# Gate products in three rounded terms, with the weights' low parts kept in DRAM

## The chip, the cores and the metric

The kernel runs on one core of one Trainium2 chip. The metric is the time of one execution on the device in microseconds (us), the median of several runs. Engines are called by name: TensorE (PE, with its weight loads as PEld), VectorE (DVE), ScalarE (ACT), GpSimd (POOL) and SyncE (SP), which issues most of the DMAs.

## What is computed

For 16 batches of 512 tokens with 256 features, a transformer layer (causal self attention with 16 heads, cross attention to 64 context rows, a feed-forward layer with 1024 hidden features) and behind it a gated update, whose inputs are the layer's output and a routed mix of the context:

```python
tok = input_tokens @ W_proj + b_proj
attn = softmax(einsum('bnd,bsd->bns', prev_states, tok) / sqrt(D))
routed = einsum('bns,bsd->bnd', attn, tok)
ps_n = _ln(prev_states, g_state, beta_state)
in_n = _ln(routed, g_input, beta_input)
concat = concatenate([ps_n, in_n], axis=-1)
u = sigmoid(concat @ W_u + b_u)
r = sigmoid(concat @ W_r + b_r)
reset_in = concatenate([r * ps_n, in_n], axis=-1)
cand = tanh(reset_in @ W_n + b_n)
new_state = (1.0 - u) * prev_states + u * cand
return _ln(new_state, g_out, beta_out)
```

`prev_states` is the layer's output for the 512 tokens of a batch. Each of `W_u`, `W_r` and `W_n` is 512 x 256, so each gate has, for the two halves of its output features, two products with the state's 256 features and two with the input's, every one 128 x 128 by 128 x 512.

## The kernel before

The work of a batch is cut into stages: N (load and first norm), P (queries, keys, values and the row maxima of the scores), A (self attention), B (the rest of the layer and the gates) and F (last norm and output). A software pipeline runs them for different batches in one turn: in a turn of the loop, B works on one batch, A on the next, P on the one after and N on the one after that, while F ends the batch before. Phases `fillx`, `fill0`, `fill1` and `fill2` start the pipeline, `loop` has 13 turns, `drain0` to `drain2` empty it. 16 gate stages run in all: one in `fill2`, 13 in the loop, one each in `drain0` and `drain1`.

The order of the steps within a turn is written out by hand in the string `ORDER`, one word a step (`Bra.0` is step 0 of `ra` in stage B). Each engine runs, in that order, the part that it has in a step; between engines there are only semaphores. TensorE's results go to rings of PSUM tiles (three `bank`, one `acc`, two `wide`); a step that reuses a tile waits until the last reader of its old content is done, so the order also sets these waits.

The steps that the prediction speaks of: `xT`, `route`, `tok`, `routeT`, `routed` make the routed tokens. `psnT` turns the normed state (TensorE transposes, ScalarE writes features with gain and bias into `psnT`), `innT` the normed routed tokens (into `hT`). `ra` and `rb` are the state and the input half of the reset gate's products, `u` the update gate, `n` the candidate. They are `gate(...)` in TensorE's part, plain f32 products. ScalarE takes tanh of each, and VectorE's `reset` forms the reset state in `t_r`. `Pmax.17` to `Pmax.21` are units of P's score maxima, which fill TensorE's time while the chain of norms runs. `Pnegm` turns the maxima, from where four small DMAs put them into the queries' tile for the next turn's `Ast.0`. `bias_a`, `bias_b` and `bias_c` add a bias row on GpSimd; `hide` masks scores there; `..._rstd` is the root of a norm there, `..._norm` its application on VectorE.

The feed-forward layer already works with rounded parts (type `f32r`): a high part, the value rounded, and a low part, what the rounding left. Its products are high by high, low weights by high features, and high weights by low features. `gT_hi` and `gT_lo` hold its hidden features in parts; the probabilities of self attention lie in the place of `gT_hi`, and the queries and results of cross attention in that of `gT_lo`.

Of the kernel before, what the change touches and what calls it, by code (L numbers as in the profile page):

```python
# [5 lines left out]
def build(nc, x, ctx_768, l0_wqkv, l0_wproj_sa, l0_bproj_sa, l0_g1, l0_b1, l0_wq_ca, l0_wkv_ca, l0_wproj_ca,  # L6
# [37 lines left out]
    with es:  # L44
# [21 lines left out]
        w_u = sb("w_u", [P, 2 * NF, D])  # L66
        w_r = sb("w_r", [P, 2 * NF, D])
        w_n = sb("w_n", [P, 2 * NF, D])
# [40 lines left out]
        hT = sb("hT", [P, NF, T])  # L109
# [19 lines left out]
        gT_hi, probs = sb_over("gT_hi", [P, NFF, T], f32r, "probs", [P, 2, HG, T], f32)  # L129
        turned, packed = weighed_sb[:, 0], weighed_sb[:, 1]  # L130
# [23 lines left out]
        ff_f32 = gates[:, :, :, :].rearrange("p (w k) f t -> p w (k f t)", w=2)  # L154
        xT, t_r, t_u, cand = (gates[:, k, :, :] for k in range(4))
# [5 lines left out]
        d_k = nc.dram_tensor("d_k", [2, D, T], f32, kind="Internal").ap()  # L161

# [41 lines left out]
        def maxes(lo, hi):  # L204
# [24 lines left out]
            + steps_of("Pstack0") + attend(8, 16) + maxes(0, 2) + attend(16, 18) + steps_of("Pstack1 Aprepare.1 Pv.0 Pv.1") + maxes(2, NMAX)  # L229
# [40 lines left out]
        for name, per in [  # L270
# [16 lines left out]
            ("gelu_done", NFF), ("gelu_hi", NFF), ("gelu_lo", NFF), ("x3_done", NT),  # L287
            ("rmax_done", 1), ("rbias_done", 1), ("rexp_done", NT), ("rtotal_done", 1), ("rden_done", 1),
            ("routeT_done", 1), ("routed_done", NT), ("tr_done", NF), ("tu_done", NF), ("rp_done", NF),
            ("cand_done", NF), ("diff_done", NF), ("step_done", NF), ("new_done", NF), ("new_out", 2), ("gained", NT),  # L290
            ("y_done", NT),
        ]:
            sem(name, per)
# [1096 lines left out]
```

## Time and profile before

| | us |
|---|---|
| median of 3 runs | 2273.91 (2273.3 to 2274.01) |
| the profiled execution | 2272.39 |
| its span, first to last instruction | 2270.6 |
| TensorE busy | 2111.8 (93% of the span) |
| VectorE busy | 1433.7 (63%) |
| ScalarE busy | 991.0 (44%) |
| GpSimd busy | 512.9 (23%) |

Busy times are unions of the instructions' spans. The ends of matrix products are modelled, and neighbouring products overlap in the records, so a start says more than a duration. A plain f32 product leaves two records, an `f32r` product one. "Granted clock" is the share of TensorE's full clock that it had; 1.00 is 2.4 GHz and 0.50 is 1.2 GHz. Of the chain of work that ended last, 81% of the span lies on TensorE.

### The profile page before, as it was taken

Reading aid. Unit: us, or ns where it says so; the run is one execution under the profiler, and the core shown is the slowest. Engines: PE = TensorE matmul, PEld = TensorE weight load, DVE = VectorE, ACT = ScalarE, POOL = GpSimd, SP = SyncE. Lnnn points to the kernel's source line nnn. Section 1 sums busy time; section 2 is a strip of 40 time slices with the busy share of each in tenths; the row PEclk is TensorE's granted clock in tenths of the full one; section 3 lists DMA queues with packets and bytes.
Section 4 is the critical chain, followed back from the end, with each engine's and each line's share of the span. In section 5 each row is a group of like instructions: output and inputs, shape, how many; then the busy total and the mean of one; then the engine's idle time right before and its main releaser. Section 6 shows DMA issues by size and latency. Waiting matters only on the chain.

```text
span 2270.6 us, 33143 instructions
## 1 busy us (share of the span) xinstructions
PE 2111.8 (93%) x12897; PEld 1276.3 (56%) x12897; DVE 1433.7 (63%) x2828; ACT 991.0 (44%) x1555; POOL 512.9 (23%) x719
## 2 busy tenths in 40 slices
PE   4789999999999999999999999999999999999996
PEld 2345647556565755646565564656556475656563
DVE  4375757666675767667576666757666675755443
ACT  1325354452535445254544525454453545445232
POOL 1112131321412132131212213121221412123111
PEclk8669999999999999999999999999999999999998
DMA  6413021030301103031120302112030210200000
GB/s 179 136 31 100 13 75 50 13 103 13 101 21 66 55 18 103 13 95 28 54 62 22 103 13 90 33 49 67 22 103 13 85 37 31 75 13 10 10 10 10
DMA packets 82459, 120.47 MB, mean 53 GB/s; under 512 B 15360, under 2 KB 38080, under 8 KB 82304
## 3 DMA queue, kind: packets, MB, share of 16 engines
q1 hardware_dynamic: 80000, 109.96, 16.1%
q0 software_dynamic: 2304, 8.39, 1.1%
q8 instruction: 103, 1.69, 0.3%
q14 instruction: 52, 0.43, 0.1%
HBM read 75.32 MB, written 41.94 MB: 52 GB/s over the span
## 4 chain that ended last, share of the span: by engine, by line
PE 81%; DVE 10%; ACT 4%; issue 2%; POOL 1%; SPq 1%; DMA 1%; DVEq 0%; ACTq 0%; POOLq 0%
PE bank L1324 11%; PE bank L1084 8%; PE acc L1205 6%; PE bank L1257 6%; PE bank L1244 5%; PE wide L1146 5%; PE wide L1193 5%; PE bank L1072 4%; PE bank L1272 3%; PE wide L1216 3%; PE bank L1167 3%; PE bank L1276 3%; PE bank L1262 3%; PE bank L1273 3%; PE bank L1093 2%
## 5 line engine op out<-in xcount | busy, mean ns | idle before, releaser
L742 ACT ACTIVATE probs<-wide 128x1024 f32<-128x1024 f32 (+2 forms) x384 | 321.3, 882 | 258.8 <-PE wide L1193 211.5
L907 DVE TENSOR_REDUCE negm<-wide 128x2 f32<-128x768 f32 (+3 forms) x352 | 381.6, 1119 | 45.8 <-PE wide L1154 43.7
L619 POOL TENSOR_TENSOR rstd<-ve,neg_half 128x4 f32<-128x4 f32 x96 | 97.5, 1016 | 1064.6 <-DVE ve L864 1064.6
L650 POOL TENSOR_SCALAR_AFFINE_SELECT probs<-probs 128x512 f32<-128x512 f32 x256 | 166.3, 652 | 627.9 <-ACT probs L742 627.3
L1146 PE MATMUL wide<-k_st,q_st 48*128 48x128 f32 (+3 forms) x1024 | 184.4, 406 | 25.4 <-DVE negm L907 12.5
L1205 PE MATMUL acc<-probs,v_sa 128*32 128x512 f32 (+3 forms) x2048 | 187.8, 449 | 2.9 <-POOL probs L650 2.8
L1193 PE MATMUL wide<-q_st,k_st 50*128 50x512 f32 (+3 forms) x1024 | 169.8, 378 | 19.9 <-ACT probs L742 11.4
L1193 PEld LDWEIGHTS wide<-q_st,k_st 50*128 50x128 f32 x1024 | 96.3, 189 | 121.1 <-ACT probs L742 50.7
L889 DVE TENSOR_TENSOR parts<-bank,parts 128x512 fp32r<-128x512 f32 x64 | 44.2, 692 | 173.5 <-ACT parts L693 171.3
L1272 PE MATMUL bank<-wff_hi,gT_hi 128*128 128x256 f32 x512 | 149.2, 291 | 0.0
L1146 PEld LDWEIGHTS wide<-k_st,q_st 48*128 48x128 f32 x1024 | 95.8, 198 | 93.7 <-issue 54.9
L1273 PE MATMUL bank<-wff_lo,gT_hi 128*128 128x256 f32 x512 | 142.9, 279 | 0.0
L1276 PE MATMUL bank<-wff_hi,gT_lo 128*128 128x256 f32 x512 | 142.9, 279 | 0.0
L1084 PE MATMUL bank<-hT_a,wqkv 128*128 128x512 f32 x256 | 122.5, 623 | 2.8 <-ACT hT_a L672 2.8
L760 ACT ACTIVATE hT_a<-bank,bff 128x512 f32<-128x512 f32 x128 | 88.3, 690 | 73.9 <-PE bank L1262 64.3
L1023 DVE TENSOR_TENSOR gT_lo<-hT_a,gT_hi 128x512 fp32r<-128x512 f32 x128 | 88.2, 689 | 47.6 <-ACT gT_hi L762 47.5
L1154 PE MATMUL wide<-mask_bf,halves_bf 64*128 64x128 bf16 (+3 forms) x1408 | 117.5, 238 | 0.0
L774 ACT ACTIVATE gates<-bank 128x512 f32<-128x512 f32 x32 | 17.4, 595 | 212.4 <-PE bank L1072 212.4
L1257 PE MATMUL bank<-h_parts,wff_hi 128*128 128x512 f32 x256 | 109.1, 426 | 1.0 <-ACT h_parts L681 1.0
L914 DVE TENSOR_REDUCE negm<-bank 128x8 f32<-128x512 f32 x128 | 82.5, 686 | 40.6 <-PE bank L1167 40.6
L992 DVE TENSOR_TENSOR gates<-gates 128x512 f32<-128x512 f32 x32 | 22.2, 692 | 133.5 <-ACT gates L807 133.5
L1257 PE MATMUL bank<-h_parts,wff_lo 128*128 128x512 f32 x256 | 101.3, 396 | 0.0
(166 smaller groups left out, 4225.1 us busy)
## 6 DMA issues: line engine op xcount, KB each, us to landing
q_st<-d_q SPq DMA_DIRECT2D x192, 128.0 KB, 3.1
k_st<-d_k SPq DMA_DIRECT2D x192, 128.0 KB, 3.4
d_q<-parts SPq DMA_DIRECT2D x64, 256.0 KB, 2.6
d_k<-parts SPq DMA_DIRECT2D x64, 256.0 KB, 2.0
x_ln<-in_x_dram SPq DMA_DIRECT2D x16, 512.0 KB, 3.9
xs<-in_x_dram SPq DMA_DIRECT2D x16, 512.0 KB, 3.9
out_dram<-gates POOLq DMA_DIRECT2D x16, 512.0 KB, 3.5
gates<-in_L_xattn_Wff_dram SPq DMA_DIRECT2D x2, 1024.0 KB, 6.7
```

Of the source, the lines that this page charges most:

```text
L650: pool.affine_select(out=block, in_=block, compare_op=ALU.is_ge, fill=0.0, base=0, pattern=[[0, HG], [1, P]], channel_multiplier=-1).then_ ...
L742: act.activation(heads.rearrange("p (r i) t -> p r i t", i=2), ps[:, :, 0:len(pairs) * w].rearrange("p i (r t) -> p r i t", t=w), ACT.Exp, ...
L907: dve.tensor_reduce(negm[:, qb, h:h + 2 * per].rearrange("p (m e) -> p e m", e=2), ps[:, :, 0:per * w].rearrange("p a (h w) -> p a h w", w ...
L1084: last = pe.matmul(ps[:, :], w[:, kt, at + f * P:at + f * P + P], rhs[:, kt, :], start=(kt == 0), stop=(kt == NF - 1))
L1146: pe.matmul(ps[:, e, at:at + w], q_st[64 * e:64 * e + SA_K, m, qb * P:qb * P + P], k_st[64 * e:64 * e + SA_K, m, 0:w], start=(i < 2), stop ...
L1193: last = pe.matmul(ps[:, i, at * w:at * w + w], k_st[64 * i:64 * i + SA_KM, m, kb * P:kb * P + P], q_st[64 * i:64 * i + SA_KM, m, kb * P:T ...
L1205: last = pe.matmul(ps[j * QW:j * QW + QW, kb * P:T], v_sa[:, kb, (HG * g + j) * (DH + 1):(HG * g + j) * (DH + 1) + QW], probs[:, st % 2, j ...
L1257: pe.matmul(ps[:, :], w[:, kt, cols_f], h3_hi[:, kt, :], start=first, stop=False)
L1272: pe.matmul(ps[:, 0:D], gT_hi[:, f, tokens], wff2_hi[:, f, :], start=(f == 0), stop=False)
L1273: pe.matmul(ps[:, 0:D], gT_hi[:, f, tokens], wff2_lo[:, f, :], start=False, stop=False)
L1276: last = pe.matmul(ps[:, 0:D], gT_lo[:, f, tokens], wff2_hi[:, f, :], start=False, stop=(f == NFF - 1))
L1324: last = pe.matmul(ps[:, :], w[:, kt, f * P:f * P + P], rhs[:, kt % NF, :], start=(starts and kt == kts[0]), stop=(ends and kt == kts[-1]))
```

## The change

Every gate product becomes three `f32r` products: high weights by high features, low weights by high features, high weights by low features. For that

- in `fill1` a new step `split_gates` splits the three gates' weights: ScalarE writes rounded copies, GpSimd subtracts them from the weights, SyncE stores the low parts in DRAM (`d_w`), and ScalarE writes the high parts over the weights;
- in each turn a new step `gates_lows` loads the three low parts, 512 KB each, into the first six of the eight tiles of `gT_hi`, as soon as the feed-forward's residual (`x3_done`) is complete; the last two take the high part of the reset state;
- `psnT` and `innT` write two versions each on ScalarE (rounded and full), and new steps `psn_low` and `inn_low` on VectorE subtract them into `gT_lo`;
- `reset` on VectorE forms the reset state rounded, in full, and its low part: three operations a half instead of one;
- `ra` needs only the state's parts, `rb` adds the input's; `rb.0` does the high products of the first half alone, and `rb.1` those of the second and then the low products of both;
- the string `ORDER` is written anew.

The core of the diff:

```diff
+        w_lo = [gT_hi[:, 2 * k:2 * k + 2, :].rearrange("p a (c n) -> p (a c) n", n=D) for k in range(3)]
+        rp_hi = gT_hi[:, 6:8, :]
+        psn_hi, psn_lo, inn_hi, inn_lo = (gT_lo[:, 2 * k:2 * k + 2, :] for k in range(4))
...
+            def gates_lows(b, _):
+                if now.phase == "fill2":
+                    sp.wait_ge(gates_out, 48)
+                sp.wait_ge(S["x3_done"], n("x3_done", b, NT))
+                for k in range(3):
+                    sp.dma_start(w_lo[k].bitcast(f32), d_w[k]).then_inc(S[f"w_lo_in{k}"], 16)
...
+            def gates_low(b, _):
+                for k, (w, _hi) in enumerate(GATES):
+                    pool.wait_ge(gates_hi, k + 1)
+                    pool.tensor_tensor(first_lo[k], w[:, :, :], first_hi[k].bitcast(f32), ALU.subtract)\
+                        .then_inc(gates_lo, 1)
...
+            def turned_parts(use, dst, dst_hi, name, gain, bias):
+                def step(b, _):
+                    for f in range(NF):
+                        ps = full(act, now, (use, f))
+                        for to, done in ((dst_hi, f"{name}_hi_done"), (dst, f"{name}_done")):
+                            act.activation(to[:, f, :], ps[:, :], ACT.Identity, scale=col(gain, f), bias=col(bias, f))\
+                               .then_inc(S[done], 1)
+                return step
...
+            def gates_high(b, _):
+                act.wait_ge(prepared, N_PREPARED)
+                for k, (w, _hi) in enumerate(GATES):
+                    act.activation(first_hi[k], w[:, :, :], ACT.Copy).then_inc(gates_hi, 1)
+                for k, (_w, hi) in enumerate(GATES):
+                    act.wait_ge(gates_lo, k + 1)
+                    act.activation(hi[:, :, :], first_hi[k].bitcast(f32), ACT.Copy).then_inc(gates_hi, 1)
...
                 dve.wait_ge(S["tr_done"], n("tr_done", b, f + 1))
+                dve.scalar_tensor_tensor(out=rp_hi[:, f, :], in0=t_r[:, f, :], scalar=1.0, in1=psnT[:, f, :],
+                                         op0=ALU.add, op1=ALU.mult).then_inc(S["rp_hi_done"], 1)
+                dve.wait_ge(S["rp_hi_done"], n("rp_hi_done", b, f + 1))
                 dve.scalar_tensor_tensor(out=t_r[:, f, :], in0=t_r[:, f, :], scalar=1.0, in1=psnT[:, f, :],
                                          op0=ALU.add, op1=ALU.mult).then_inc(S["rp_done"], 1)
+                dve.wait_ge(S["rp_done"], n("rp_done", b, f + 1))
+                dve.tensor_tensor(rp_lo[:, f, :], t_r[:, f, :], rp_hi[:, f, :].bitcast(f32), ALU.subtract)\
+                   .then_inc(S["rp_lo_done"], 1)
...
+            STATE, INPUT, RESET = ("psn", psn_hi, psn_lo, 0), ("inn", inn_hi, inn_lo, NF), ("rp", rp_hi, rp_lo, 0)
+            def by_high(b, ps, k, part, f, first, start):
+                name, hi, _, row = part
+                for kt in range(NF):
+                    if first:
+                        pe.wait_ge(S[f"{name}_hi_done"], n(f"{name}_hi_done", b, kt + 1))
+                    pe.matmul(ps[:, :], GATES[k][1][:, row + kt, f * P:f * P + P], hi[:, kt, :], start=start and kt == 0,
+                              stop=False)
+                    if first and kt == 0:
+                        pe.wait_ge(S[f"w_lo_in{k}"], n(f"w_lo_in{k}", b, 16))
+                    pe.matmul(ps[:, :], w_lo[k][:, row + kt, f * P:f * P + P], hi[:, kt, :], start=False, stop=False)
+            def reset_input(b, f):
+                tiles = [TILES[ring][k] for ring, k, _, _ in (PLACE[now.phase, ("r", g)] for g in range(2))]
+                by_high(b, tiles[f], 0, INPUT, f, f == 0, False)
+                for g in range(2 if f else 0):
+                    by_low(b, tiles[g], 0, INPUT, g, g == 0, True).then_inc(filled(now, ("r", g)), 1)
...
-                "routed": route_tokens, "ra": gate("r", w_r, psnT, "psn_done", (0, 1), ends=False),
-                "rb": gate("r", w_r, psnT, "psn_done", (2, 3), starts=False),
-                "u": gate("u", w_u, psnT, "psn_done", (0, 1, 2, 3)),
-                "n": gate("n", w_n, t_r, "rp_done", (2, 3, 0, 1)), "new": new_turn,
+                "routed": route_tokens, "ra": reset_state, "rb": reset_input,
+                "u": gate("u", 1, (STATE, INPUT)), "n": gate("n", 2, (INPUT, RESET)), "new": new_turn,
```

TensorE's program in a turn of the loop, from the transposes of the routing weights (`ident,weighed_sb`) on; `ident,xh` are the transposes of the normed state, `k_st,q_st` with the two `mask_bf` rows is one unit of the score maxima. Before:

```order
L1300 MATMUL bank<-ident,weighed_sb 128x128 x2
L1146 MATMUL wide<-k_st,q_st 128x512 x2
L1154 MATMUL wide<-mask_bf,halves_bf 128x128 x2
L1154 MATMUL wide<-mask_bf,halves_bf 128x64 x2
L1072 MATMUL bank<-ident,xh 128x128 x8
L1311 MATMUL bank<-tok,weighed_sb 128x256 x4
L1324 MATMUL acc<-hT_a,w_r 128x512 x2
```

After:

```order
L1375 MATMUL bank<-ident,weighed_sb 128x128 x2
L1147 MATMUL bank<-ident,xh 128x128 x8
L1221 MATMUL wide<-k_st,q_st 128x512 x2
L1229 MATMUL wide<-mask_bf,halves_bf 128x128 x2
L1229 MATMUL wide<-mask_bf,halves_bf 128x64 x2
L1386 MATMUL bank<-tok,weighed_sb 128x256 x4
L1399 MATMUL acc<-gT_lo,w_r_hi 128x512
L1403 MATMUL acc<-gT_lo,gT_hi 128x512
L1399 MATMUL acc<-gT_lo,w_r_hi 128x512
L1403 MATMUL acc<-gT_lo,gT_hi 128x512
L1411 MATMUL acc<-gT_lo,w_r_hi 128x512 x2
```

The state's transposes now stand ahead of the score unit, and the two plain products of the first half became six.

The input half of the reset gate in the same turn, behind the transposes of the normed routed tokens, where `acc` holds the first half of the reset gate and `bank` the second. Before:

```order
L1072 MATMUL bank<-ident,xh 128x128 x8
L1324 MATMUL acc<-hT,w_r 128x512 x2
L1324 MATMUL bank<-hT,w_r 128x512 x2
L1101 MATMUL acc<-ident,ctx_sb 128x128
L1101 MATMUL acc<-ident,ctx_sb 64x128
```

After:

```order
L1147 MATMUL bank<-ident,xh 128x128 x8
L1399 MATMUL acc<-gT_lo,w_r_hi 128x512
L1403 MATMUL acc<-gT_lo,gT_hi 128x512
L1399 MATMUL acc<-gT_lo,w_r_hi 128x512
L1403 MATMUL acc<-gT_lo,gT_hi 128x512
L1399 MATMUL bank<-gT_lo,w_r_hi 128x512
L1403 MATMUL bank<-gT_lo,gT_hi 128x512
L1399 MATMUL bank<-gT_lo,w_r_hi 128x512
L1403 MATMUL bank<-gT_lo,gT_hi 128x512
L1411 MATMUL acc<-gT_lo,w_r_hi 128x512 x2
L1411 MATMUL bank<-gT_lo,w_r_hi 128x512 x2
```

Both halves of the reset gate are now complete only at the end of the step, close to each other.

GpSimd's program in a turn, from the end of the cross attention on: `bproj_ca_row`, `bff_row` and `bproj_sa_row` are `bias_b`, `bias_c` and `bias_a`, `probs` are masks, `rstd` roots of norms. Before:

```order
L650 AFFINE_SELECT probs<-probs 128x4x128 x4
L630 TENSOR_TENSOR xs<-xs,bproj_ca_row 128x256 x4
L650 AFFINE_SELECT probs<-probs 128x4x128 x2
L619 TENSOR_TENSOR rstd<-ve,neg_half 128x4
L650 AFFINE_SELECT probs<-probs 128x4x128 x2
L630 TENSOR_TENSOR xs<-xs,bff_row 128x256 x4
L619 TENSOR_TENSOR rstd<-ve,neg_half 128x4 x2
L630 TENSOR_TENSOR xs<-xs,bproj_sa_row 128x256 x4
L619 TENSOR_TENSOR rstd<-ve,neg_half 128x4
```

After:

```order
L682 AFFINE_SELECT probs<-probs 128x4x128 x3
L662 TENSOR_TENSOR xs<-xs,bproj_ca_row 128x256 x4
L682 AFFINE_SELECT probs<-probs 128x4x128 x3
L651 TENSOR_TENSOR rstd<-ve,neg_half 128x4
L682 AFFINE_SELECT probs<-probs 128x4x128 x2
L662 TENSOR_TENSOR xs<-xs,bff_row 128x256 x4
L651 TENSOR_TENSOR rstd<-ve,neg_half 128x4 x3
L662 TENSOR_TENSOR xs<-xs,bproj_sa_row 128x256 x4
```

`bias_b` moved ahead of one mask, and `bias_a` behind the root of the next batch's first norm.

## Rows read from the trace of the kernel before

**Rows 1.** One turn of the loop as one window.
```profile
core 0: us, PE busy (x) PEld busy (x) DVE busy (x) ACT busy (x) POOL busy (x), PEclk, DMA share, GB/s
958.30:1091.70 133.40, 128.24 (x790) 77.39 (x789) 88.70 (x176) 60.97 (x96) 31.67 (x43) 0.99 0.19 53
```

**Rows 2.** TensorE, timeline of the gate stage: start, us, what.
```profile
1073.05 1.98 PE L1324 MATMUL acc<-hT,w_r 128*128 128x512 f32 x4 [0.76 <-ACT hT L672]
...
1077.53 1.98 PE L1324 MATMUL bank<-hT_a,w_u 128*128 128x512 f32 x4 [0.56 <-ACT gates L801]
...
1082.78 1.88 PE L1324 MATMUL bank<-hT,w_u 128*128 128x512 f32 x4
1084.50 0.60 PE L1178 MATMUL bank<-ident,nm 128*32 128x128 f32 x4
...
1091.80 1.31 PE L1111 MATMUL bank<-ctxT,wkv_ca 128*128 128x64 f32 x7
```

**Rows 3.** The chain that ended last, first feed-forward layer: start, us.
```profile
1025.06 0.92 PE bank L1257 x4
1025.99 0.47 PE bank L1262 x2
```

**Rows 4.** TensorE, timeline ahead of the gate stage's input half.
```profile
1061.84 0.50 PE L1146 MATMUL wide<-k_st,q_st 48*128 48x512 f32 x2 [0.25 <-DVE negm L907]
```

**Rows 5.** ScalarE, timeline of the same stretch.
```profile
1063.39 1.45 ACT L672 ACTIVATE hT_a<-bank,cols 128x512 f32<-128x512 f32 x2 [1.38 <-PE bank L1072]
1064.73 1.57 ACT L794 ACTIVATE gates<-bank,rden 128x256 f32<-128x256 f32 x4
1072.22 1.45 ACT L672 ACTIVATE hT<-bank,cols 128x512 f32<-128x512 f32 x2 [5.92 <-PE bank L1072]
```

**Rows 6.** VectorE, timeline of the gate stage.
```profile
1055.34 0.42 DVE L967 TENSOR_TENSOR xs<-bank,xs 128x256 f32<-128x256 f32 x1 [0.90 <-PE bank L1276]
...
1065.24 1.52 DVE L857 BATCH_NORM_STATS2 stats<-gates 128x6 f32<-128x256 f32 x4 [0.67 <-ACT gates L794]
...
1068.78 3.01 DVE L875 TENSOR_SCALAR xh<-gates,mv,rstd 128x256 f32<-128x256 f32 x4 [1.12 <-POOL rstd L619]
1071.71 2.34 DVE L907 TENSOR_REDUCE negm<-wide 128x2 f32<-128x1024 f32 x2
1075.79 0.69 DVE L986 SCALAR_TENSOR_TENSOR gates<-gates,hT_a 128x512 f32<-128x512 f32 x1 [1.74 <-ACT gates L801]
...
1081.68 1.38 DVE L875 TENSOR_SCALAR x_ln<-x_ln,mv,rstd 128x256 f32<-128x256 f32 x4 [1.13 <-POOL rstd L619]
```

**Rows 7.** GpSimd, timeline: its bias adds in one turn.
```profile
1003.97 2.79 POOL L630 TENSOR_TENSOR xs<-xs,bproj_ca_row 128x256 f32<-128x256 f32 x4
...
1068.71 2.93 POOL L630 TENSOR_TENSOR xs<-xs,bproj_sa_row 128x256 f32<-128x256 f32 x4
```

**Rows 8.** VectorE, timeline of the cross attention's norms.
```profile
1002.32 0.43 DVE L944 TENSOR_TENSOR weighed_sb<-weighed_sb,inv 128x256 f32<-128x256 f32 x1
...
1006.09 0.95 DVE L944 TENSOR_TENSOR weighed_sb<-weighed_sb,inv 128x256 f32<-128x256 f32 x1
```

**Rows 9.** TensorE, timeline at the cross attention's projection.
```profile
1009.33 3.29 PE L1244 MATMUL bank<-wproj_ca,across 128*128 128x256 f32 x7 [0.78 <-DVE across L949]
```

**Rows 10.** DMA issues of one load (count, KB each, median us to landing).
```profile
xs<-in_x_dram SPq DMA_DIRECT2D x16, 512.0 KB, 3.9
```

**Rows 11.** TensorE, timeline at the end of the first fill.
```profile
78.21 1.22 PE L1193 MATMUL wide<-q_st,k_st 50*128 50x512 f32 x4 [5.19 <-DMA q_st<-nmT]
```

**Rows 12.** Windows of the second fill and of the first draining turn.
```profile
106.00:108.00 2.00, 1.24 (x10) 0.37 (x10) 1.18 (x3) 1.76 (x3) 0.81 (x2) 1.00 0.65 204
108.00:110.00 2.00, 2.00 (x16) 0.62 (x12) 0.00 (x0) 0.99 (x1) 0.46 (x1) 0.58 0.77 208
...
2117.20:2121.00 3.80, 1.73 (x9) 0.80 (x8) 2.56 (x4) 0.82 (x2) 2.41 (x4) 1.00 0.00 0
```

**Rows 13.** ScalarE, timeline of the second fill.
```profile
153.21 0.59 ACT L731 ACTIVATE nmT<-bank 32x512 fp32r<-32x512 f32 x1 [27.08 <-PE bank L1178]
```

More of the change, by code:

```diff
@@ L154, in build @@
         ff_f32 = gates[:, :, :, :].rearrange("p (w k) f t -> p w (k f t)", w=2)
+        first_hi = [gT_lo[:, 2 * k:2 * k + 2, :].rearrange("p a (c n) -> p (a c) n", n=D) for k in range(3)]
+        first_lo = [part.rearrange("p a (c n) -> p (a c) n", n=D)
+                    for part in (h3_parts[:, 0], h3_parts[:, 1], gT_lo[:, 6:8, :])]
         xT, t_r, t_u, cand = (gates[:, k, :, :] for k in range(4))
@@ L651, in hide @@
                                    pattern=[[0, HG], [1, P]], channel_multiplier=-1).then_inc(S["hidden"], 1)
-            run(pool, now, {"hide": hide, **{f"{ln}_rstd": root(ln) for ln in NORMS},
+            def gates_low(b, _):
[3 more added lines that the diff above has]
+                        .then_inc(gates_lo, 1)
+            run(pool, now, {"split_gates": gates_low, "hide": hide, **{f"{ln}_rstd": root(ln) for ln in NORMS},
                             "bias_a": bias(xs, bproj_sa_row, "x_res_in", 16, "x_biased"),
@@ L1019, in h3_low, with low_of, step @@
                        .then_inc(S["h3_lo_done"], 1)
+            def low_of(name, src, hi, lo):
+                def step(b, _):
+                    for f in range(NF):
+                        dve.wait_ge(S[f"{name}_done"], n(f"{name}_done", b, f + 1))
+                        dve.tensor_tensor(lo[:, f, :], src[:, f, :], hi[:, f, :].bitcast(f32), ALU.subtract)\
+                           .then_inc(S[f"{name}_lo_done"], 1)
+                return step
             def hidden_low(b, f):
@@ L1313, in route_tokens @@
                     last.then_inc(filled(now, ("routed", i)), 1)
-            def gate(use, w, first, first_ready, kts, starts=True, ends=True):
-                def step(b, f):
-                    ring, k, _, _ = PLACE[now.phase, (use, f)]
-                    ps = free(pe, now, b, (use, f)) if starts else TILES[ring][k]
-                    for kt in kts:
-                        rhs, ready, c = ((first, first_ready, kt + 1) if kt < NF else (hT, "inn_done", kt - NF + 1))
-                        if f == 0:
-                            pe.wait_ge(S[ready], n(ready, b, c))
-                        last = pe.matmul(ps[:, :], w[:, kt, f * P:f * P + P], rhs[:, kt % NF, :],
-                                         start=(starts and kt == kts[0]), stop=(ends and kt == kts[-1]))
-                    if ends:
-                        last.then_inc(filled(now, (use, f)), 1)
+            STATE, INPUT, RESET = ("psn", psn_hi, psn_lo, 0), ("inn", inn_hi, inn_lo, NF), ("rp", rp_hi, rp_lo, 0)
@@ new lines, in by_low, with reset_state @@
+            def by_low(b, ps, k, part, f, first, stop):
+                name, _, lo, row = part
+                for kt in range(NF):
+                    if first:
+                        pe.wait_ge(S[f"{name}_lo_done"], n(f"{name}_lo_done", b, kt + 1))
+                    last = pe.matmul(ps[:, :], GATES[k][1][:, row + kt, f * P:f * P + P], lo[:, kt, :], start=False,
+                                     stop=stop and kt == NF - 1)
+                return last
+            def reset_state(b, f):
+                ps = free(pe, now, b, ("r", f))
+                by_high(b, ps, 0, STATE, f, f == 0, True)
+                by_low(b, ps, 0, STATE, f, f == 0, False)
@@ new lines, in reset_input, with gate @@
+            def reset_input(b, f):
[3 more added lines that the diff above has]
+                    by_low(b, tiles[g], 0, INPUT, g, g == 0, True).then_inc(filled(now, ("r", g)), 1)
+            def gate(use, k, parts):
+                def step(b, f):
+                    ps = free(pe, now, b, (use, f))
+                    for part in parts:
+                        by_high(b, ps, k, part, f, f == 0, part is parts[0])
+                        last = by_low(b, ps, k, part, f, f == 0, part is parts[-1])
+                    last.then_inc(filled(now, (use, f)), 1)
```

29 lines of the change are left out of this document (22 added, 7 removed), and 30 rows, old and new, of the table ORDER.

## The prediction

> **What bounds the kernel now.** I read the stages by turn first: in a window of one turn of the steady loop, 133.4 us that end where a gate stage ends, TensorE is busy 128.24 us, VectorE 88.70, ScalarE 60.97 and GpSimd 31.67, at a granted clock of 0.99 [rows 1]. So TensorE sets the turn, with some 5 us of waits. Then I read the gate stage row by row on four engines, since everything that is removed lies there. One thing has to be kept in mind with PE rows: the durations are modelled and overlap, so I take starts, not durations, and call the distance of two starts the pitch.
>
> Two places where TensorE waits matter. Ahead of the input half of the reset products it waits 0.76 us and before that, between transposes, for the norm [rows 2]: the chain is routed tokens, statistics, root, norm, transposes, ScalarE's turned features. Ahead of the update products it waits 0.56 us for ScalarE's tanh of the reset gate, which holds the bank [rows 2]. Outside the stage, 0.78 us ahead of the cross attention's projection is the largest that a moved step touches [rows 9].
>
> **The products.** A gate has 8 products of 512 columns a turn, three gates 24. Two plain f32 products (four records) take 1.72 us, from 1082.78 to 1084.50, so one takes 0.86 [rows 2]. The feed-forward's first layer already runs the new form, high and low weights in turn against the same features: from 1025.06 on, six such products fill 0.92 + 0.47 us of the chain, 0.232 each [rows 3]. Three for one is 0.70, so a replaced product gives 0.16 us. Update and candidate hold 16 of the 24, and from the start at 1077.53 to the end at 1091.80 TensorE waits for nothing [rows 2]: 16 x 0.16 = 2.5 us a turn. The 4 state products and the 4 input products of the reset gate lie in the stretch that a latency chain sets, so I cost them with it.
>
> What sits behind update and candidate must not turn into a wait. The maxima's transposes stay between them. From the end of those transposes to the next scores the turn had 6.9 us (about 1084.9 to 1091.8) and the context's products of some 1.0; now it has 24 x 0.232 = 5.6 and 1.0, so 6.6. In the fill the same way through ScalarE and four small DMAs let TensorE wait 5.19 us [rows 11]. So 1.4 us stay, less 0.3 for a tanh that now stands just ahead on ScalarE; without that cover each us late would be a us of every turn. VectorE's reset grows from one pass a half to three, 0.69 us each [rows 6]: its six passes and the small split of the maxima take some 5 us from the first tanh, and the candidate's reset products come 12 + 6 products and the transposes later, over 8 us after it. The cover is 3 us.
>
> The Trainium skill's page "TensorE: Matmul & The Clock Gate", section "Back-to-back issue gap", gives a sustained spacing of about 131 ns for 512 columns with a weight load each. By that the 48 products of update and candidate would take 6.3 us instead of 11.1, and a turn would gain 4.8 us more. The feed-forward's rows show 232 ns for just this pattern, so I take the row and give the page's time, 14 x 4.8 = 67 us below mine, no chance of its own.
>
> **The chain ahead of the update products.** Worked from the old starts:
> - The state's transposes now come ahead of one score unit instead of behind it. In the old order that unit starts at 1061.84 after a 0.25 us wait [rows 4]; the transposes can take its place, so ScalarE gets them about 0.95 us earlier, at 1062.45 instead of 1063.39 [rows 5].
> - ScalarE turns them with four activations instead of two. Two take 1.45 and start 0.67 apart [rows 5]; four end at 1065.1. The routed tokens' four copies follow at 1065.1 instead of 1064.73.
> - VectorE's two new subtractions for the state wait for ScalarE's last one and take 0.69 each (the nearest row is a pass of 512 columns [rows 6]); statistics end near 1067.5 instead of 1066.76 [rows 6]. The norm that follows the root starts near 1069.6, not 1068.78: 0.8 late.
> - The norm takes 3.01 us for four passes [rows 6] while GpSimd adds a bias for 2.93 us from 1068.71 [rows 7]. The next norm of the same size takes 1.38 without one [rows 6]. The new order puts that bias add behind the next batch's root, so the norm takes 1.38: ends near 1071.0, and the transposes' results reach ScalarE near 1071.4 instead of 1072.22: 0.8 early.
> - ScalarE makes high half, full, high half, full: the second high half ends 3 x 0.67 + 0.7 later, at 1073.5 with its signal. TensorE does two products, waits about 0.9, does two more, four of the other half (to 1075.0), then the low ones, which need VectorE's subtractions behind two score maxima of 2.34 us [rows 6]: 1073.4 and 1074.2 to 1074.9, just in time. Reset products end at 1075.4 and 1075.9; the two tanh end near 1077.0, and the update products start at 1077.05 instead of 1077.53.
>
> So 0.5 us of gain, though TensorE does 1.3 us less there: the rest turns into waits for ScalarE. Bounds: if the added ScalarE and VectorE work (1.33 + 0.7 + 0.67 + 0.7 + 0.7 for a second tanh that no longer comes early) all lay in series, 4.1 us against 1.6 for the freed norm and 0.95 for the earlier transposes, the start would be 1.6 us late; if none of it showed, 1.6 us early. I take 0.5, by the starts above.
>
> **Other moves.** GpSimd's bias add of the cross attention now runs ahead of a mask instead of behind it. In the old order, from 1003.97, it overlaps a multiply of the cross attention's last norm that takes 0.95 instead of 0.43 us [rows 7, 8]; TensorE waits 0.78 for that chain [rows 9], so 0.5 us go. The second norm's transposes come 0.6 us later behind two weighings, ahead of one step of filler instead of two: I charge 0.2. The remaining moves swap neighbours that wait for nothing.
>
> **The transfers.** Three of 512 KB are issued when the feed-forward's residual is done, near 1055.8 [rows 6], and the next residual's 512 KB behind them; one such load lands in 3.9 us [rows 10]. All 2 MB at the 204 GB/s of a dense window [rows 12] take 10.3 us, so the first part lands between 1059.7 and 1066; TensorE comes to it behind the routed tokens' products, near 1065 (their copies run from 1064.73 [rows 5]). What it might cost, up to 1 us, lies ahead of a wait of about 1 us for the norm, so nothing. Update's and candidate's parts are wanted 11 and 17 us later. In the fill the split is six ScalarE copies (at most 1.4 each, two passes of 0.69) and three GpSimd subtractions (2.9 each, from the bias add): 17 us, beside 27.08 us in which ScalarE has nothing to do [rows 13]. Nothing there either; uncovered it would cost 17 us once.
>
> **Sum.** 2.5 + 0.5 + 0.5 - 0.2 = 3.3 us a turn. 14 turns (the last fill and 13 of the loop) give 46.5. In the two draining turns there is no score unit to move ahead and in the first the bias add still meets the norm: the chain comes 1.7 to 2 us late against 2.5, so about 1 and 0.6, 1.6 in all. 2272.4 - 48 = 2224 against the profiled execution (span 2270.6 and 1.8 around it); the runs' median lies 1.5 above, so I say 2225.
>
> **Rivals.**
> 1. *The new parts eat the gain.* The added ScalarE and VectorE passes stand in series (the lower bound above): 2.5 - 1.6 + 0.5 - 0.2 = 1.2 us a turn, 18 in all with the draining turns, 2256. For it: ScalarE is waited for at both places already. Against it: the freed norm, 1.6 us, stands in the rows.
> 2. *All of it hides.* The start comes 1.6 early: 2.5 + 1.6 + 0.5 - 0.2 = 4.4 us a turn, 64 in all, 2210. For it: my estimate has several steps that meet within 0.1 us.
> 3. *The clock falls in the gate stage* (slower). From the state products' end to the update products TensorE will have about 4.5 us of work in 8. In the fill a stretch with waits, 1.24 us busy of 2, is followed by two us at a clock of 0.58 instead of 1.00 [rows 12]. If half clock (1.2 GHz) came so in each turn and lasted ten us, it would cost 5 us of products: 1.7 a turn more than the gain, 2297. It decides from 6.6 us at half clock a turn. Against it: in the first draining turn TensorE was busy 1.73 of 3.80 us at a clock of 1.00 [rows 12]. The same page of the Trainium skill, section "A second HAM failure mode: psum-queue depth-cycling", says that short idles between groups of matmuls are enough to make the clock swing; the draining turn speaks against it, the fill for it.
> 4. *The change brings no gain*: the plain products were covered by waits. Rows 2 show them back to back, so hardly.
>
> **Numbers.** Forecast (2213 to 2238) 0.57; rival 1 (2238 to 2265) 0.18; rival 2 (below 2213) 0.16; rival 3 0.06; rival 4 0.03. A measurement can tell 0.2%, 4.5 us, from no change. Faster by more 0.91, same 0.03, slower 0.06. The range takes in most of rivals 1 and 2: 2200 to 2250.
>
> **What the new profile would show.** Gate records at 0.233 pitch; update products' start to candidate's end 14.3 - 2.5 = 11.7 us; the norm ahead of the input products at 1.4 instead of 3.0 us; the wait ahead of the cross projection near 0.25; waits of about 0.9 us inside the input products; turns of about 130 us. A clock below 0.98 in the turns, a wait for the low weights' DMA, or a wait for the maxima's DMAs ahead of the scores would make me wrong.

## The result and the profile after

The changed kernel takes 2233.12 us (median of 4 runs, 2232.37 to 2233.53) against 2273.61 for the kernel before on the same chip: the ratio is 0.9822, 95% interval 0.9805 to 0.9839. That is 40.5 us faster, where the forecast said 48.6, and it lies inside the range. The spans of the two profiled executions differ by 39.4 us (2270.6 and 2231.2).

The page of the changed kernel, busy time by engine (share of the span, instructions):

```profile
PE 2065.0 (93%) x13281; PEld 1349.0 (60%) x13281; DVE 1511.0 (68%) x2956; ACT 1034.9 (46%) x1625; POOL 518.1 (23%) x722
```

TensorE still sets the time. A turn is best measured by the distance of two starts of ScalarE's copies of the state, which begin each gate stage. ScalarE, timeline, at the start of the first four gate stages of the changed kernel:

```profile
257.83 1.08 ACT L832 ACTIVATE gates<-bank 128x512 f32<-128x512 f32 x2 [13.84 <-PE bank L1147]
...
390.71 1.08 ACT L832 ACTIVATE gates<-bank 128x512 f32<-128x512 f32 x2 [13.84 <-PE bank L1147]
...
523.61 1.09 ACT L832 ACTIVATE gates<-bank 128x512 f32<-128x512 f32 x2 [13.84 <-PE bank L1147]
...
653.16 1.09 ACT L832 ACTIVATE gates<-bank 128x512 f32<-128x512 f32 x2 [13.84 <-PE bank L1147]
```

The same view of the kernel before, second to fourth gate stage:

```profile
390.50 1.09 ACT L774 ACTIVATE gates<-bank 128x512 f32<-128x512 f32 x2 [13.82 <-PE bank L1072]
...
523.33 1.09 ACT L774 ACTIVATE gates<-bank 128x512 f32<-128x512 f32 x2 [13.84 <-PE bank L1072]
...
656.10 1.09 ACT L774 ACTIVATE gates<-bank 128x512 f32<-128x512 f32 x2 [13.82 <-PE bank L1072]
```

Before, a turn takes 132.8 us. After, the third takes 129.55, as do the ten that follow it (129.5 to 129.9), but the first two take 132.88 and 132.90. So an ordinary turn gains 3.26 us, and the first two show the 132.8 of before. I call a turn of a kernel's shortest usual length undisturbed. All lengths of turns are read from the one profiled execution of a kernel, the times are medians of several.

One undisturbed turn of the changed kernel as a window, then two stretches of its first gate stage and the same two of a later one; the third number from the end is the granted clock, and the first behind the comma TensorE's busy time:

```profile
944.48:1074.03 129.55, 124.31 (x822) 81.41 (x821) 93.64 (x185) 64.08 (x101) 31.54 (x43) 1.00 0.21 67
258.00:262.00 4.00, 2.98 (x24) 2.67 (x24) 2.80 (x12) 1.17 (x4) 1.02 (x1) 0.92 0.88 321
262.00:270.00 8.00, 8.00 (x34) 5.24 (x32) 5.01 (x8) 4.27 (x11) 0.00 (x0) 0.50 0.29 102
...
1042.00:1046.00 4.00, 2.99 (x24) 2.46 (x24) 2.80 (x12) 1.17 (x4) 1.02 (x1) 1.00 0.87 322
1046.00:1054.00 8.00, 8.00 (x50) 5.46 (x49) 6.96 (x17) 5.29 (x13) 0.17 (x1) 1.00 0.29 104
```

In the first gate stage the clock falls to 0.50 (1.2 GHz) for some ten us, and 34 matmuls run in 8 us where 50 run at 1.00. What went before is the same in both: 2.98 and 2.99 us of TensorE work in 4.

The gate stage of an undisturbed turn, TensorE (answers to [rows 2]):

```profile
1057.51 0.50 PE L1399 MATMUL acc<-gT_lo,w_r_hi 128*128 128x512 f32 x1 [0.76 <-ACT gT_lo L728]
...
1058.85 0.50 PE L1399 MATMUL acc<-gT_lo,w_r_hi 128*128 128x512 f32 x1 [0.62 <-ACT gT_lo L728]
...
1061.75 0.44 PE L1176 MATMUL acc<-ident,ctx_sb 128*128 128x128 f32 x2 [0.32 <-ACT gates L859]
1062.32 0.50 PE L1399 MATMUL bank<-gT_lo,w_u_hi 128*128 128x512 f32 x1
...
1074.03 1.31 PE L1186 MATMUL bank<-ctxT,wkv_ca 128*128 128x64 f32 x7
```

From the update's first product to the candidate's end it takes 11.71 us, without a wait, instead of 14.27. `gT_lo` in these rows is the place of the features' high parts, `L728` ScalarE's step that writes them.

VectorE (answers to [rows 6]), and under it GpSimd's bias add (answers to [rows 7]):

```profile
1054.87 1.38 DVE L934 TENSOR_SCALAR xh<-gates,mv,rstd 128x256 f32<-128x256 f32 x4 [1.12 <-POOL rstd L651]
...
1069.38 3.06 DVE L934 TENSOR_SCALAR x_ln<-x_ln,mv,rstd 128x256 f32<-128x256 f32 x4 [1.12 <-POOL rstd L651]
...
1077.01 0.68 DVE L956 TENSOR_TENSOR k_diag<-bank,k_rows 128x512 f32<-128x512 f32 x1
```

```profile
1069.32 2.98 POOL L662 TENSOR_TENSOR xs<-xs,bproj_sa_row 128x256 f32<-128x256 f32 x4
```

The norm of the input takes 1.38 us instead of 3.01. The bias add has moved beside the norm of the next batch, and now that one takes 3.06. TensorE doesn't wait for it here.

TensorE's waits, summed over the span (us in total, times, longest):

```profile
PE acc L1399 <- ACT gT_lo L728: 20.4, 30, 0.8
...
PE bank L1319 <- DVE across L1008: 10.5, 16, 0.7
...
PE bank L1159 <- ACT hT L710: 3.1, 16, 0.3
```

No row of this view names the low weights' DMAs.

### The profile page after: what moved, and what is told of

It reads as the page before. It is cut to its first block, busy times and chain, and to the rows that moved or that the text cites. A ratio compares the mean times of both kernels' runs of the same rounds, so it can differ in the third digit from the quotient of the medians.

```text
span 2231.2 us, 34164 instructions
## 1 busy us (share of the span) xinstructions
PE 2065.0 (93%) x13281; PEld 1349.0 (60%) x13281; DVE 1511.0 (68%) x2956; ACT 1034.9 (46%) x1625; POOL 518.1 (23%) x722
## 4 chain that ended last, share of the span: by engine, by line
PE 81%; DVE 8%; ACT 6%; issue 2%; POOL 1%; SPq 1%; DMA 1%; DVEq 0%; ACTq 0%; POOLq 0%
PE bank L1159 8%; PE acc L1280 7%; PE bank L1332 6%; PE bank L1319 5%; PE wide L1221 5%; PE bank L1147 4%; PE wide L1268 4%; PE bank L1399 3%; PE bank L1347 3%; PE bank L1403 3%; PE wide L1291 3%; PE bank L1242 3%; PE bank L1307 3%; PE bank L1411 3%; PE bank L1351 3%; PE bank L1337 3%
## 5 line engine op out<-in xcount | busy, mean ns | idle before, releaser
L1403 PE MATMUL bank<-gT_lo,gT_hi 128*128 128x512 f32 x256 | 102.1, 399 | 0.0
```

Source lines behind the costliest of these rows:

```text
L1403: pe.matmul(ps[:, :], w_lo[k][:, row + kt, f * P:f * P + P], hi[:, kt, :], start=False, stop=False)
```

## The experiments

Where an order is changed, the diff shows the words of `ORDER` that move. "Undisturbed" is the shortest turn that recurs, taken as above; e1 and e3 have no turn without a fall of the clock, and so none.

**e1: the new products in the old order.**

```diff
  (ORDER of the kernel before)
- "... Bpsn_norm BxT ... Pmax.19 Binn_stat.0 ... BinnT Brb.0 ..."
+ "... Bpsn_norm Bgates_lows BxT ... Pmax.19 Bpsn_low Binn_stat.0 ... BinnT Binn_low Brb.0 ..."
```

> The new products and the new parts, with every other step in the order of before. Theory (the sum's own terms): the products keep their 2.5 us a turn, but the state's transposes come 0.95 us later again and the norm of the input runs beside GpSimd's bias add again, so the update products start some 1.8 us later than in the changed kernel, and the two moves outside the gate stage give back 0.1: turns of 131.3 us where the changed kernel's undisturbed ones take 129.55, 2257 us in all. Rival (the products alone do it, the order counts for nothing): turns of 129.5, 2233.

Measured: 2275.94 us, ratio to before 1.0006 (0.9996 to 1.0016). The whole gain is gone. Update and candidate take 11.71 us here too, and thirteen turns take 132.9 to 133.4. All of them have a fall of the clock behind the input's norm; a window ahead of it and the one with the fall:

```profile
1070.50:1074.50 4.00, 2.35 (x10) 1.10 (x10) 4.00 (x5) 1.46 (x3) 1.97 (x3) 0.96 0.00 0
1074.50:1078.00 3.50, 3.10 (x8) 2.26 (x8) 1.67 (x3) 1.33 (x2) 0.00 (x0) 0.55 0.00 0
```

So both forecasts were wrong. Turns are 3.5 us longer than the changed kernel's undisturbed ones. If the fall costs 1.7 us, as it does in the kernel before (see the end), some 1.8 are left for the order, near the 1.7 that I expected; since no turn here is without a fall, this split is an estimate and not shown.

**e2: the old products in the new order.**

```diff
  (the kernel before, with ORDER of the changed kernel)
- "... Bgates_lows ... Bpsn_low ... Binn_low ..."
```

> The plain f32 products of before in the new order, without the three new steps. Theory: the freed norm and the earlier transposes are worth at most the waits that TensorE has in the gate stage of before, 0.25, 0.76 and 0.56 us; I expect 0.9 of these, less 0.1 for the moves outside: undisturbed turns of 132.0 us instead of 132.81, 2262 in all, and a norm of the input near 1.4 us. Rivals: the order is worth as much as the products, turns of 131.2 and 2250; or it is worth nothing without them, 132.8 and 2273.

Measured: 2272.03 us, 0.9986 (0.9972 to 0.9999). VectorE's norm of the input, timeline:

```profile
1201.45 1.38 DVE L875 TENSOR_SCALAR xh<-gates,mv,rstd 128x256 f32<-128x256 f32 x4 [1.12 <-POOL rstd L619]
```

Undisturbed turns take 131.2 us, as the first rival said, so the order alone is worth 1.6. But there are only three of them; the other ten take 132.8 to 135.5, and the time is within the 0.2% that can't be told from before. All ten have a fall behind the cross attention's projection, 86 to 89 us after the copies that begin the turn and so far from the gate stage. The kernel before has the same fall in its first, sixth and thirteenth turn, those of 134.5 us. In its first turn, TensorE's wait there, then windows ahead of the fall and with it:

```profile
343.65 4.97 PE L1244 MATMUL bank<-wproj_ca,across 128*128 128x256 f32 x14 [0.78 <-DVE across L949]
```

```profile
340.00:343.80 3.80, 2.56 (x11) 0.91 (x12) 3.52 (x8) 3.16 (x4) 2.28 (x4) 1.00 0.88 200
343.80:347.30 3.50, 3.50 (x9) 2.79 (x10) 1.79 (x5) 0.00 (x0) 0.07 (x1) 0.51 0.05 9
```

**e3: only the bias add put back.**

```diff
- "... Nln1_rstd Aready Ak2 Abias_a "
+ "... Abias_a Nln1_rstd Aready Ak2 "
```

> The changed kernel with one step put back: GpSimd's bias add for the next batch ahead of that batch's root again, so that it runs beside VectorE's norm of the input. Theory: the norm takes 3.0 instead of 1.4 us, TensorE's wait ahead of the input products grows by that, and the update products start 1.6 us later: undisturbed turns of 131.15 us, 2257 in all. Rival (the norm's time lies under ScalarE's passes and TensorE's other work): turns of 129.55, 2233.

Measured: 2273.29 us, 0.9999 (0.999 to 1.0008). One word of `ORDER` takes all 40 us. VectorE's norm, and then windows from the wait for it on:

```profile
1335.74 3.01 DVE L935 TENSOR_SCALAR xh<-gates,mv,rstd 128x256 f32<-128x256 f32 x4 [1.12 <-POOL rstd L652]
```

```profile
1334.00:1338.00 4.00, 2.87 (x16) 1.58 (x16) 2.81 (x9) 0.00 (x0) 3.30 (x5) 1.00 0.00 0
1338.00:1342.00 4.00, 2.86 (x7) 1.49 (x8) 3.61 (x5) 2.68 (x4) 0.60 (x1) 0.56 0.01 2
1342.00:1346.00 4.00, 3.82 (x10) 2.62 (x8) 0.69 (x1) 0.80 (x3) 0.00 (x0) 0.59 0.00 0
```

The norm takes 3.01 us as expected, TensorE gets its four parts one by one, and then the clock is at half for 7 us. Turns take 132.3 to 134.8, mostly 133.0.

**e4: the state's transposes behind a score unit again.**

```diff
- "... BpsnT Pmax.19 ..."
+ "... Pmax.19 BpsnT ..."
```

> The changed kernel with the state's transposes behind one score unit again instead of ahead of it. Theory: ScalarE gets them 0.95 us later, everything up to the tanh of the reset gate comes as much later: undisturbed turns of 130.5 us, 2247 in all. Rival (the routed tokens' products and VectorE's maxima set the start of the statistics anyway): turns within 0.2 of 129.55, 2233.

Measured: 2242.63 us, 0.9866 (0.9844 to 0.9888); the profiled execution is the longest of four, 2250.87. Undisturbed turns take 130.15: 0.6 us more, not 0.95. TensorE's routed products then wait for ScalarE's fourth pass over the state, which is rare in the changed kernel (0.7 us in all):

```profile
1444.65 1.13 PE L1387 MATMUL bank<-tok,weighed_sb 64*128 64x256 f32 x4 [0.37 <-ACT hT_a L729]
```

**e5: e3 with the wait filled.** The transposes of the identity give no result.

```diff
                     for t in range(NT):
+                        for _ in range((5, 2, 2, 2)[t] if use == "innT" else 0):
+                            pe.transpose(ps[0][:, t * P:t * P + P], ident[:, :], ident[:, :])
                         pe.wait_ge(S[ready], n(ready, b, t + 1))
```

> The kernel of e3, with idle TensorE time ahead of the input's transposes filled: five transposes of the identity ahead of the first wait for VectorE's norm and two ahead of each of the next three, into the bank's columns that the true transposes write next. They add no result. Theory (half clock is what e3 lost most by, and the idle time brings it): the clock stays at 1.00 there and only the longer norm is left, undisturbed turns of 131.0 us, 2247 in all. Rival (the norm's delay itself, through the chain, costs 3.4 us a turn): turns stay at 133.0, 2273.

Measured: 2272.31 us, 0.9981 (0.9964 to 0.9997). The same windows as in e3, and TensorE's row at the second high half:

```profile
1334.00:1338.00 4.00, 3.86 (x25) 2.48 (x24) 2.85 (x9) 0.00 (x0) 3.37 (x5) 1.00 0.00 0
1338.00:1342.00 4.00, 2.52 (x10) 1.53 (x11) 3.62 (x5) 2.79 (x4) 0.55 (x1) 0.89 0.01 2
1342.00:1346.00 4.00, 3.69 (x12) 2.47 (x10) 0.98 (x2) 1.07 (x2) 0.00 (x0) 0.68 0.00 0
```

```profile
1341.29 0.80 PE L1402 MATMUL acc<-gT_lo,w_r_hi 128*128 128x512 f32 x1 [0.62 <-ACT gT_lo L729]
```

TensorE is now busy for 3.86 us of 4 ahead of the transposes, and in this turn the fall still comes, later and shorter, behind the waits for ScalarE (0.76 and 0.62 us). Only four of the thirteen turns have it there. Six others keep their clock through the gate stage and have a fall behind the cross attention's projection instead, like this one in the seventh turn:

```profile
1143.00:1146.50 3.50, 3.50 (x10) 2.80 (x9) 2.09 (x6) 0.00 (x0) 0.01 (x1) 0.52 0.12 38
```

Two turns have no fall, and these take 131.2 us: so the longer norm by itself costs 1.65, as forecast for e3. The rest of the 3.4 that e3 lost a turn is, by this, half clock. That filling one wait would hold the clock was wrong: the turn has a fall elsewhere. How long the clock is at half differs between executions of the same kernel: ten of this one take 2262.86 us (granted clock 0.964) to 2277.13 (0.956), ten of e2 2264.06 (0.965) to 2275.83 (0.959).

**e6: the wait ahead of the routing scores filled.**

```diff
                 ps = free(pe, now, b, ("route", 0))
+                for _ in range(7):
+                    pe.transpose(ps[:, 0:P], ident[:, :], ident[:, :])
```

> The changed kernel with seven transposes of the identity ahead of the routing scores, where TensorE waits 1.11 us in each turn for ScalarE's copies of the state; they go into the bank that the scores write next and add no result. In the first two turns the granted clock falls to half right behind that wait. Theory (that idle time brings the fall): the two falls go, these turns become 129.55 instead of 132.9, 6.7 us less, 2226 in all. Rival (the falls in the first two turns come from elsewhere): 2233, or more where the transposes delay the scores.

Measured: 2228.3 us, 0.979 (0.9771 to 0.9809). The first two turns take 129.5, one later turn 131.2. But the first gate stage also starts 1.9 us later (259.7), so this run doesn't tell the filled wait from the shifted start.

**e7: all turns 4 us later.**

```diff
                     ps = [free(pe, now, b, (use, f)) for f in range(NF)]
+                    for _ in range(30 if use == "ln3T" and now.phase == "fill2" else 0):
+                        pe.transpose(ps[0][:, 0:P], ident[:, :], ident[:, :])
```

> The changed kernel with 30 transposes of the identity, once, in the last stage of the fill, so that all turns start some 4.0 us later and are otherwise the same. Theory A (the two falls of the clock depend on when a turn starts): their number changes, and the time is off from 2233 + 4 by one or two times 3.35 us or more: 2230, 2234, 2240 or 2244. Theory B (they belong to the first two turns, by what these do): 2237, with the same two turns of 132.9.

Measured: 2232.48 us, 0.9809 (0.9789 to 0.9829): 4 us of added work for nothing. Windows of its first gate stage, which starts at 261.77; they lie 4 us behind those of the changed kernel above:

```profile
262.00:266.00 4.00, 3.05 (x26) 2.51 (x26) 2.80 (x12) 1.17 (x4) 1.02 (x1) 1.00 0.88 308
266.00:274.00 8.00, 8.00 (x50) 5.48 (x50) 6.90 (x17) 5.23 (x12) 0.23 (x1) 1.00 0.30 111
```

The same work keeps its clock. Both falls are gone, one comes in the eleventh turn (131.2), behind the cross attention's projection. The time is none of those that Theory A names, since that fall costs 1.7 and not 3.35, but what it says holds: with the same idle times, whether the clock falls goes with when a turn starts. Turns of one execution say so too: in e2 the lengths repeat every four turns (132.9, 132.9, 131.2, 135.5), and in e12 the third, seventh and eleventh have a fall and no others, though all do the same work.

**e8: two terms for update and candidate.** The product of the low weights with the high features is left out there.

```diff
+                    if k == 0:
                         pe.matmul(ps[:, :], w_lo[k][:, row + kt, f * P:f * P + P], hi[:, kt, :], start=False, stop=False)
```

> The changed kernel without the low weights' products of the update and candidate gates (that third of the three terms is left out, 16 products a turn). Theory (these products fill TensorE's time one for one, and the maxima's way to the scores still has about 1.5 us to spare): 16 x 0.232 = 3.7 us a turn less, of which up to 0.3 come back as a wait ahead of the scores: turns of 126.0 us, 2178 in all. Rivals: the way of the maxima was already as long as the candidate's products, then only the update's 1.86 us show, turns of 127.7 and 2204; or the clock falls with the lighter load, above 2204.

Measured: 2224.99 us, 0.9774 (0.9753 to 0.9795). Undisturbed turns, two of the thirteen, take 128.7, so of 3.7 us only 0.8 show. TensorE behind the candidate, and VectorE's row that releases it, and the window right behind that:

```profile
1071.01 0.74 PE L1268 MATMUL wide<-q_st,k_st 50*128 50x512 f32 x4 [0.20 <-DMA q_st<-nmT]
...
1076.63 3.23 PE L1319 MATMUL bank<-wproj_sa,attT 128*128 128x256 f32 x8 [2.41 <-DVE k_diag L956]
```

```profile
1075.80 0.68 DVE L956 TENSOR_TENSOR k_diag<-bank,k_rows 128x512 f32<-128x512 f32 x1
```

```profile
1077.00:1080.60 3.60, 3.60 (x13) 2.93 (x12) 1.52 (x4) 0.00 (x0) 0.00 (x0) 0.53 0.00 0
```

The scores wait 0.20 us for the maxima, so that way has 1.86 - 0.20 = 1.7 us to spare in the changed kernel. What I had not seen is the projection's bank: VectorE frees it behind the new state's six passes, which come behind the norm that runs beside the bias add. And ten of the turns have a fall right behind this wait (0.53 in the window above), as the last rival had it; the time is 47 us above the forecast 2178.

**e9, e10: two orders that should shorten the chain.** In e9 ScalarE's loop goes over the two versions outside and the halves inside; in e10 one word moves.

```diff
-                    for f in range(NF):
-                        ps = full(act, now, (use, f))
-                        for to, done in ((dst_hi, f"{name}_hi_done"), (dst, f"{name}_done")):
+                    for to, done in ((dst_hi, f"{name}_hi_done"), (dst, f"{name}_done")):
+                        for f in range(NF):
+                            ps = full(act, now, (use, f))
```

```diff
- "... ActxT Nln1_stat.1 Bu.0 Bu.1 ..."
+ "... Nln1_stat.1 Bu.0 ActxT Bu.1 ..."
```

> The changed kernel with ScalarE making both high halves of the turned features first and then both full ones, instead of high, full, high, full. Theory: TensorE's 0.62 us of wait for the second high half goes, of which about half comes back as a wait for VectorE's low part of the first half, which now starts 0.67 us later: undisturbed turns of 129.25 us, some 4 us less, 2229 where the clock does as before. Rival (VectorE's low parts become the end of the chain with the whole of it): turns of 129.55 or a little above.

> The changed kernel with the context's transposes behind the update gate's first products instead of ahead of them, where they wait 0.32 us for the tanh that frees their bank. Theory: that wait goes, turns of 129.25 us, 2229 where the clock does as before. Rival (the update's own bank waits for the same tanh): the wait moves to the update products, turns of 129.55.

Measured: e9 2228.89 us, 0.9805 (0.979 to 0.9819); e10 2232.58, 0.9821 (0.9805 to 0.9838), where one of four executions took 2274.11. TensorE's waits in e9, and the one in e10:

```profile
1046.35 1.13 PE L1386 MATMUL bank<-tok,weighed_sb 64*128 64x256 f32 x4 [0.62 <-ACT hT_a L728]
...
1056.23 0.51 PE L1411 MATMUL acc<-gT_lo,w_r_hi 128*128 128x512 f32 x1 [0.17 <-DVE gT_lo L1091]
```

```profile
1061.24 0.50 PE L1400 MATMUL bank<-gT_lo,w_u_hi 128*128 128x512 f32 x1 [0.89 <-ACT gates L860]
```

In e9 the wait for the second high half goes, but the routed products wait 0.62 us for the state's first full pass and the low products 0.17: turns of 129.4. In e10 the rival holds: the update's own bank waits for the tanh too, turns of 129.7 to 129.8. None of its thirteen turns has a fall; that it is no faster than the changed kernel comes from the fill, since its first gate stage starts at 262.3 instead of 257.8.

**e11, e12: the best of these, with the transposes of e6.** e11 joins e9, e10 and e6; e12 has e9's order for the input's features alone, and e6.

> Both orders of e9 and e10 and the seven transposes of e6 ahead of the routing scores, as the best version that the runs point to. Theory: the two gains add, turns of 128.95 us, and with as few falls of the clock as in e6 2220 in all. Rivals: the end of the turn on VectorE, which held e8 at 128.7, still leaves room for this, so if the turns stay above 129.2 the gains overlap; or the shifted turns meet falls of the clock again, 1.3 to 3.4 us for each, up to 2240.

> The changed kernel with both high halves first for the input's features alone (in e9 the state's features had this order too, and the routed tokens' products then waited 0.62 us for ScalarE), the context's transposes where they were, and the seven transposes of e6. Theory: the update products start 0.2 us earlier than in the changed kernel, undisturbed turns of 129.35 us, and with as few falls of the clock as in e11 2220 in all. Rival (the time hangs on where the falls of the clock lie more than on 0.2 us): 2224 to 2240, though turns without a fall take 129.35.

Measured: e11 2223.49 us, 0.9783 (0.9766 to 0.9799), the fastest of all; e12 2226.77, 0.9792 (0.9776 to 0.9809). e11's turns take 129.6 where 128.95 was forecast, no shorter than the changed kernel's, but none of the thirteen has a fall of the clock. e12's undisturbed turns take 129.3, the expected 0.2 us less, and three of the thirteen have a fall (131.0). Over these turns the two are equal within a us (1685.1 and 1686.0). Of the 4.9 us between the spans of their profiled executions 3.7 lie in the fill: e11's first gate stage starts at 257.1, that of e12 at 260.8, with a granted clock from 100 to 170 us of 0.71 and 0.60. Why the clock of the fill differs between them was not tested.

## Why the prediction was right, and where not

**The products.** Forecast 2.5 us a turn, measured 14.27 - 11.71 = 2.56. The pitch is 0.233 us. By the Trainium skill's page "TensorE: Matmul & The Clock Gate", section "Back-to-back issue gap" (131 ns for 512 columns), its 48 products would take 6.3 us, an estimate from that figure; no row here comes near it.

**The chain ahead of the update products.** Forecast 0.5 us, measured 0.85: from the copies of the state to the update's first product it takes 1062.32 - 1041.83 = 20.49 us after and 1077.53 - 1056.19 = 21.34 before. The term was too small by 0.35. Its steps came as worked out: the norm takes 1.38, the wait for the second high half is 0.62 (forecast 0.9). e3 and e5 show which step carries it: with the norm at 3.0 a turn is 1.65 longer. e4 shows the earlier transposes at 0.6, mis-sized at 0.95.

**The bias add of the cross attention.** Forecast 0.5 us, measured 0.1: the wait at the projection went from 0.78 to 0.65 [rows 9]. The step that failed is "TensorE waits 0.78 for that chain, so 0.5 us go": the multiply did get shorter, 0.95 to 0.42, but VectorE then waits 0.26 for TensorE's own last weighing, and the next multiply, beside a mask on GpSimd, takes 0.60 instead of 0.42. VectorE, and TensorE's weighing ahead of it:

```profile
993.37 0.42 DVE L1003 TENSOR_TENSOR weighed_sb<-weighed_sb,inv 128x256 f32<-128x256 f32 x1
994.06 0.72 DVE L997 STREAM_TRANSPOSE weighed_sb<-bank 128x512 f32<-128x512 f32 x1 [0.26 <-PE bank L1307]
...
995.10 0.60 DVE L1003 TENSOR_TENSOR weighed_sb<-weighed_sb,inv 128x256 f32<-128x256 f32 x1
```

```profile
992.86 1.08 PE L1307 MATMUL bank<-gates,v_ca 128*64 128x512 f32 x4
```

**The second norm's transposes.** Charged 0.2, measured 3.1 / 16 = 0.2.

**The sum for a turn.** 2.56 + 0.85 + 0.1 - 0.2 = 3.3, as forecast and as the turns show (3.26). That it came out so well is luck in part: two terms were off by 0.35 and 0.4 in opposite directions. (14 turns of 3.3 are 46.2, where the prediction wrote 46.5.)

**The transfers.** Nothing waits for the low weights' DMAs, as forecast. The split in the fill is hidden too, as far as the rows show: of TensorE's waits from 60 to 256 us none names it, and e11 with it begins its first gate stage at 257.1, as e2 does without.

**From a turn to the kernel.** Here 8 us went missing. 14 stages at 3.3 us hold only where the clock does: the first two gave 1.6 and 0.0 (against turns of 134.5, itself with a fall, and 132.8 before), the last of the loop 0.3 (116.7 to 116.4, with half clock for some 7 us). The draining turns were to give 1.6 and gave 0, the first of them at a granted clock of 0.95 instead of 0.98. The fill ends 1.8 us later (257.83 instead of 256.04), with no new wait but more half clock. A window of it before, and the same after:

```profile
100.00:170.00 70.00, 58.52 (x381) 31.43 (x376) 41.94 (x65) 20.70 (x31) 13.81 (x20) 0.68 0.17 48
...
100.00:170.00 70.00, 59.53 (x367) 32.34 (x360) 41.01 (x63) 24.91 (x35) 19.25 (x22) 0.63 0.24 69
```

In the other direction, two more of the turns of before had falls of 1.7 us. e7 and e10, whose first gate stages start 4 us later and whose first two turns have no fall, show that the first two losses belong to the start and not to the work. The prediction had named a clock below 0.98 in the turns as a sign of being wrong: these two have 0.96, the other eleven 1.00.

**Rival 3 was mis-stated.** I took the falls of the clock as one event for all turns, with a chance of 0.06. The runs show them turn by turn, each behind a wait of TensorE, but not the same wait: in the gate stage in the changed kernel, e1 and e3, behind the bank of the projection of self attention in e8, and at the cross attention's projection, 84 to 89 us after the turn's first copies, in the kernel before, e6, e7, e12 and most turns of e2; in e5 and e9 the place changes from turn to turn. e1, e2, e3 and e5 have undisturbed turns that are, or by the forecast should be, 131.2 to 131.4 us, each some 1.5 us faster than before, and all four land at 2272 to 2276, since most of their turns have a fall. Each part of the change alone would have measured as nothing.

The windows of 4 us ahead of the falls hold 2.35 us of TensorE work in e1, 2.87 in e3 and 2.98 in the changed kernel's first turn, but 2.99 and 3.05 in windows without a fall (a later turn, e7), so idle time alone doesn't decide. The Trainium skill's page "TensorE: Matmul & The Clock Gate", section "A second HAM failure mode: psum-queue depth-cycling", tells of a kernel in which frequent short idles between groups of matmuls make the clock swing. e1 and e3 agree with that. What else decides, beyond the time at which a turn starts, stays open; that e3's falls would go without both the norm's wait and ScalarE's was not tried.

## What to carry to other kernels

- Take what a step is worth from undisturbed turns, and look at the granted clock turn by turn before a variant is called useless: a gain of 1.6 us a turn that leaves TensorE waiting in one place can be paid back in full as half clock.
- A bias add on GpSimd beside a norm on VectorE costs the norm 1.6 us in both places measured. Move it beside a norm that nobody waits for, and remember where it went: in e8 that norm stands in the chain that TensorE waits for next (by its rows; no run took the add away there).
- When a wait is shortened, look for the second input of the same step. At the projection of the cross attention and at the update's bank (e10) it took over at once.
- Compare kernels turn by turn and the fill by itself: of the 4.9 us between e11 and e12, 3.7 lie ahead of the first turn.

## What the hardware showed unexpectedly

- One fall of the granted clock costs 1.7 us (132.8 to 134.5 before, 129.5 to 131.2 in e6 and e7) or twice that (129.55 to 132.9). The granted clock is at half for some 3.5 us in the first case (343.80 to 347.30 in the kernel before) and for some ten in the second. The same instructions 4 us later, or in a later turn, have none.
- VectorE's four passes of a norm take 1.38 us alone and 3.01 to 3.06 beside GpSimd's four adds, one pass for one add of some 0.75 us. The adds keep their 2.9 to 3.0 us, the norm takes their pace. The Trainium skill's page "SBUF — State Buffer", section "SBUF: two separate sides", calls the port that the two share a lock held for a whole instruction. The rows agree with that.
